# Identity products between the column scores of an eight-core Sinkhorn attention block

### Which function is being tuned?

```python
h = concatenate([cls, patches @ W + b, txt], axis=1)          # (64, 274, 192)
scores = einsum('bhsd,bhtd->bhst', q, k) / sqrt(D)            # q, k from layernorm(h)
for _ in range(3):
    u = log_mu - logsumexp(scores + u[:, None] + v[None, :], -1) + u
    v = log_mu - logsumexp(scores + u[:, None] + v[None, :], -2) + v
attn = exp(scores + u + v) * s                                 # the plan
h = h + layernorm(ctx @ Wo + bo + hidden)                      # ctx = attn @ v
h = h + W1 @ gelu(W0 @ layernorm(h) + b0) + b1
```

### Which lines change?

Behind the column scores 3, 5, 7 and so on to 25 of each image (twelve of the 27) TensorE multiplies the 128 x 128 f32 identity by itself. The result goes to columns 384 to 511 of `sums_bank`, which nothing else writes or reads. There is no wait and no signal on it.

```diff
+SPARE = 512 - P
...
+            def keep_busy(image, k):
+
+                if live(image) and k > 1 and k % 2:
+                    nc.tensor.matmul(sums_bank[:, SPARE:SPARE + P], ident[:], ident[:], start=True,
+                                     stop=True)
+
             def one_pass(it):
...
                 for k in range(2):
                     score_tile(it + 2, COLUMNS, k)
+                    keep_busy(it + 2, k)
                 ffn_down(it, 0)
                 context(it + 1, 0)
                 for k in range(2, 9):
                     score_tile(it + 2, COLUMNS, k)
+                    keep_busy(it + 2, k)
                 context(it + 1, 1)
                 for k in range(9, 13):
                     score_tile(it + 2, COLUMNS, k)
+                    keep_busy(it + 2, k)
                 ffn_down(it, 1)
                 for k in range(13, 17):
                     score_tile(it + 2, COLUMNS, k)
+                    keep_busy(it + 2, k)
                 values(it + 3, 1)
                 for k in range(17, 21):
                     score_tile(it + 2, COLUMNS, k)
+                    keep_busy(it + 2, k)
                 out_proj(it + 1, 0)
                 for k in range(21, 26):
                     score_tile(it + 2, COLUMNS, k)
+                    keep_busy(it + 2, k)
                 values(it + 3, 2)
                 score_tile(it + 2, COLUMNS, 26)
+                keep_busy(it + 2, 26)
```

### What did one profiled run look like?

How to read it: one execution, slowest core, us unless ns; L and a number is a source line. 1 busy time by engine, 2 the same in 40 slices (tenths; PEclk the granted TensorE clock), 3 DMA queues, 4 the chain that set the end, 5 groups by cost and what they waited for, 6 DMA issues and landing times.

```text
span 620.6 us, 13438 instructions; the slowest of 8 cores (605.1 to 620.6 us)
## 1 busy us (share of the span) xinstructions
PE 513.5 (83%) x4800; PEld 314.9 (51%) x4800; DVE 368.5 (59%) x1263; ACT 373.8 (60%) x1460; POOL 129.2 (21%) x208
## 2 busy tenths in 40 slices
PE   4457259985999989998999789989998799869956
PEld 3435015542665556655656465645555245525646
DVE  5443667466856688567755687488547753762150
ACT  0112557756668677867675777686676676663312
POOL 3328639500040105010501041103100100011010
PEclk9777655799669999998799899995699569968978
DMA  7422130023002200221012201200111000000000
GB/s 173 108 78 52 36 90 6 6 62 90 3 5 59 73 27 6 73 60 39 6 51 64 57 5 45 72 18 3 38 54 42 2 3 26 18 3 15 29 0 28
DMA packets 33852, 25.19 MB, mean 41 GB/s; under 512 B 6449, under 2 KB 32314, under 8 KB 33786
## 3 DMA queue, kind: packets, MB, share of 16 engines
q1 hardware_dynamic: 33786, 24.34, 14.6%
HBM read 10.57 MB, written 2.81 MB: 22 GB/s over the span
## 4 chain that ended last, share of the span: by engine, by line
PE 48%; ACT 16%; SPq 10%; DVE 8%; DMA 7%; POOL 5%; issue 4%; ACTq 0%; DVEq 0%; POOLq 0%
PE score L685 10%; ACT G L1056 9%; PE sums_bank L700 7%; SPq L450 5%; PE work L849 5%; PE work L888 4%; DMA a_spread<-a_rows_dram 3%; PE work L873 3%; PE work L823 3%; ACT score L1056 3%; PE work L797 2%; PE sums_bank L710 2%; PE work L831 2%; POOL out_sb L560 2%; ACT PL L1056 2%
## 5 line engine op out<-in xcount | busy, mean ns | idle before, releaser
L1056 ACT ACTIVATE score<-score,neg_r 128x274 f32<-128x274 f32 x216 | 99.7, 463 | 108.3 <-DVE neg_r L1201 107.3
L685 PE MATMUL score<-k_stack,q_stack 96*128 96x274 bf16 (+1 forms) x384 | 99.6, 334 | 31.3 <-DMA k_stack<-qk_parts 19.1
L1056 ACT ACTIVATE G<-score,neg_c 128x274 f32<-128x274 f32 x216 | 102.2, 503 | 28.9 <-DVE neg_c L1201 16.6
L1201 DVE TENSOR_REDUCE neg_r<-score 128x1 f32<-128x274 f32 x216 | 85.5, 433 | 55.6 <-PE score L685 46.2
L1201 DVE TENSOR_REDUCE neg_c<-score 128x1 f32<-128x274 f32 x216 | 87.4, 438 | 21.1 <-PE score L685 13.9
L1056 ACT ACTIVATE PL<-score 128x274 f32<-128x274 f32 x216 | 82.8, 432 | 22.6 <-PE score L685 19.1
L685 PEld LDWEIGHTS score<-k_stack,q_stack 96*128 96x128 bf16 (+1 forms) x384 | 33.4, 104 | 84.2 <-ACT PL L1056 22.3
L685 PE MATMUL score<-q_stack,k_stack 99*128 99x274 bf16 x192 | 50.9, 316 | 25.5 <-ACT G L1056 20.8
L888 PE MATMUL work<-tok_w_sb,x_sb 128*128 128x192 f32 (+1 forms) x192 | 46.6, 409 | 16.6 <-DMA h_sb<-in_cls 9.1
L585 POOL TENSOR_TENSOR rstd_b<-mv_b,minus_half 128x3 f32<-128x3 f32 x8 | 7.1, 883 | 233.9 <-DVE mv_b L1356 233.9
L1056 ACT ACTIVATION_READ_ACCUMULATOR PL<-score 128x1 f32 x216 | 52.0, 241 | 0.0
(11 more groups left out here) (185 smaller groups left out, 925.7 us busy)
## 6 DMA issues: line engine op xcount, KB each, us to landing
x_sb<-in_x SPq DMA_DIRECT2D x8, 588.0 KB, 5.4
q_stack<-qk_parts SPq DMA_DIRECT2D x48, 72.0 KB, 2.7
k_stack<-qk_parts SPq DMA_DIRECT2D x48, 72.0 KB, 2.7
a_spread<-a_rows_dram SPq DMA_DIRECT2D x32, 68.5 KB
k_stack<-qk_parts SPq DMA_DIRECT2D x48, 36.0 KB, 2.1
q_stack<-qk_parts SPq DMA_DIRECT2D x48, 36.0 KB, 2.1
out_tokens<-out_sb SPq DMA_DIRECT2D x8, 192.0 KB
a_rows_dram<-a_row SPq DMA_DIRECT2D x8, 137.0 KB, 2.2
```

The source lines that it names most:

```text
L685: last = nc.tensor.matmul(score[ring][:, 0:S], still[:, h, P * c:P * c + P], move[:, h, 0:S], start=True, stop=True)
L1056: nc.scalar.activation(dst, score[ring][:, 0:S], ACT.Exp, accum_out=total[:, col:col + 1], **bias).then_inc(score_free[ring], 1)
L1201: nc.vector.tensor_reduce((neg_r, neg_c)[phase][:, col:col + 1], tile[:, 0:S], op=ALU.max, axis=AX_X, negate=True).then_inc(max_ready[phas ...
```

### What were the times without the change?

| | before |
|---|---|
| time, median of 3 | 625.75 us (625.5 to 625.78) |
| profiled execution | 622.3 us, span of core 7 620.6 us |
| spans of the 8 cores | 605.1 to 620.6 us |
| TensorE busy, core 7 | 513.5 us (83%), 4800 products |
| ScalarE busy | 373.8 us (60%) |
| VectorE busy | 368.5 us (59%) |
| granted TensorE clock, mean | 0.847 on core 7 |
| chain that ended last | PE 48%, ACT 16%, SPq 10%, DVE 8%, DMA 7% |

### What was expected?

Where the change acts, TensorE was not taken as the limit: column scores wait for ScalarE to free a bank. 12 us gained by the clock and 7 us lost to products made 5 us faster: 620.5 us, range 606 to 636 us.

### Did it help?

New time over old: 0.9884, so faster.

The kernel with the change took 619.49 us in the median (before 625.78 us in the same comparison); the ratio to before is 0.9884, 95% interval 0.9852 to 0.9916. It is 1.2% faster. The profiled execution took 617.98 us, with a span of 616.3 us on core 2.

The account below looks back on a forecast made before the run.

Parts of the forecast that it names:

- Where the gain lies: Clock falls in the waiting column stage and stays at 1.2 GHz into the plan stage; denser work may hold 2.4 GHz.
- That TensorE waits in the column stage and has room there: Column stage: 0.18 us idle before a 0.29 us score, until ScalarE has read a bank; products behind waiting scores fit in.
- The size of one product: Each added identity product on TensorE: 0.12 to 0.18 us at full clock, up to 0.3 us at half; all 96, 17 us.
- What of it lies on the path: Products that come when TensorE catches up after context and feed-forward products push the scores behind them: 7 us.
- The price of low clock: 0.25 us lost per us of low clock, below the 0.37 from two cores, as it is partly hidden behind ScalarE.
- How much low clock goes away: Denser column-stage work removes 50 us of core 7's 190 us at half clock, gaining 12 us.
- The strongest way to the other side: Column stage still waits, clock falls as before, products run partly at half clock in a full queue: about 634 us; slower 0.38.

### Why was the prediction right in its direction, and which steps missed?

The prediction said 620.5 us, 5 us faster, from 12 us gained by a higher clock and 7 us lost to the added products. Measured were 619.5 us and 6.3 us faster. Half clock means 1.2 GHz, full clock 2.4 GHz; a pass runs from the first column score of one image to that of the next; the mean core is the mean of the eight.

**The main cause: fewer spells at 1.2 GHz that begin among the column scores or right behind them.** Between the column scores of image 1 and those of image 6 the mean core spent 26.5 us at half clock instead of 51.2 us, and the stretch fell from 319.1 to 313.1 us. Up to the first plan scores of these five images 6 spells began on the eight cores instead of 31 (32 in a second trace of before). At full clock a pass of images 2 to 4 took 61.6 us both before and after, so nothing but the clock is faster there; 18 of the 24 passes ran without a spell instead of 10. With the same 96 products moved ahead of feed-forward products, the spells stayed (66 us) and the kernel took 646.0 us. With the products kept only for images 1 to 5, the stretch was 314.4 us with 28.6 us at half clock, and the kernel took 622.9 us. The Trainium skill states the mechanism in "TensorE: Matmul & The Clock Gate", section "What's actually happening": the default state is throttled, and activity releases the throttle. By that rule, the traces agree in part: all clock records stand at 0.5 or 1.0, and with more work in the column stage, where scores wait for ScalarE to free a bank, the clock fell there 4 times instead of 18. The section "A second HAM failure mode: psum-queue depth-cycling" of the same page describes such a case, TensorE idling for moments while it goes round the PSUM banks. Once down, though, the clock can stay there while TensorE is busy: from 432 to 436 us on core 7 before it was busy for 4.00 of 4.00 us at 0.50.

**Where the gain lies: missed.** The prediction let the low clock fall in the column stage and cost its time in the plan stage, where TensorE is full. The time went away ahead of the plan scores: from the last column score to the first plan score the five images took 40.4 us instead of 46.0 us, with 0.9 us at half clock instead of 18.4 us. The plan scores themselves took 70.9 us with 22.6 us at half clock, before 70.2 us with 22.8 us.

**That TensorE waits in the column stage and has room there: right.** A middle pass at full clock took 61.6 us before and 61.6 us after. The idle time in front of the column scores fell from 25.5 to 12.3 us on the slowest core.

**The size of one product: too small.** The prediction read a row of twelve f32 records as twelve products and came to 0.12 to 0.18 us each. An f32 product is two records, so that row held six, of 0.35 us each; an identity product occupies TensorE for 0.22 us, and all 96 for 21 us, not 17.

**What of it lies on the path: too large.** It said 7 us. The middle passes at full clock show no cost of twelve products. Such passes took 61.1 to 61.7 us in the kernels without products in them, so 0.5 us a pass, 4 us for all 96, could hide in that spread. An account by the clock of the stretch from image 1 to 6 leaves room for some: 24.7 us less at half clock x 0.37 = 9.1 us, and 6.0 us measured. But its first and last pass hold other work than the three that gave the 0.37, so these 3 us are not shown to be the products' cost.

**The price of low clock: too small in the middle, too large at the ends.** It took 0.25 us per us, as a compromise between 0.37 us, read from the spans of two cores, and almost nothing, read from two neighbouring passes of 64 us of which one had 8 and the other 28 us at half clock. That second reading was wrong: the passes do not hold the same work. The later one has 585 records of TensorE instead of 608, and on the one core that had no half clock in it it took 58.7 us, not 61.6. Over the 24 passes of images 2 to 4 the price is 0.37 us before, and 0.32 to 0.40 us in every other kernel measured. The Trainium skill, same page, section "HAM oscillation — how this bites in real kernels", counts half of the throttled time as lost; by that rule, an estimate, the 24.7 us would have been worth 12.3 us. The passes measured less, and the measurement decides; that other engines set the pace in part of them is the likely reason, not shown. With the products behind images 6 and 7 alone, 8 us at half clock went away in the last passes and the kernel took 629.1 us, ratio 1.0019, so there the price was nothing. That 0.25 us lies near what the two make together (9.1 us over 40 us of half clock is 0.23) is luck.

**How much low clock goes away: 50 us of 190 was said.** From trace to trace it was 40 us of 174 in the mean core. But both traces of before are low ones: its timed executions in the other comparisons average 186 to 189 us, the change's 135 us, so some 52 us went away, and the mean core gained 8 to 10 us. The slowest core, which sets the time, gained 6.3 us: it lay about 8 us above the mean of the eight cores with the change and about 6 us before. So the amount was about right; the place, the price and the cost on the path missed. That the sum came out near is in part luck: the smaller cost was offset by a slowest core that gained 2 to 4 us less than the mean core.

**The strongest way to the other side, that the clock falls as before, did not come** in the column stage, but it holds for the plan stage: 17 spells began among the plan scores of the five images, before 11, and 6 of the 24 passes of images 2 to 4 still had one. With a product behind every column score no low clock was left between the last column score and the first plan score of images 2 to 4 and still 6 to 8 us per image within the plan stage; that kernel took 630.6 us.

**What stays open.** The products of images 0, 6 and 7 give part of the gain, and it is not placed: with them alone the mean core gained 4.0 us over the timed executions (ratio 0.9939), with those of images 1 to 5 alone 5.6 us (0.9925). Products behind image 0 alone gave a ratio of 0.9946 (0.9904 to 0.9988), and their trace places about 1 us of it. The bf16 identity gave 0.9916; its trace is 5.6 us shorter up to the plan scores and 6.3 us longer in them, with 14.7 us more at half clock. And what about the products holds the clock is not shown: an f32 product with 32 of 128 rows in the same places took TensorE longer, had more half clock (90.5 us between image 1 and 6) and took 660.4 us. The spells wander between cores and passes from run to run, and one trace of each kernel is too few to place gains of half a per cent.

### What carries over to other kernels?

Where TensorE waits in one stage and is full behind it, look at the granted clock between the two: products without a use, put into the waits, can keep it up for what stands right behind (here 40.4 us instead of 46.0 us), though not for the stage after that. Price it by passes of the same work with and without a low spell, not by the mean clock: here half clock cost 0.37 us per us in the middle passes and nothing in the last ones. Put such products only where TensorE waits, and try the cheapest form: bf16 occupied 0.06 us where f32 occupied 0.22 us, and gave as much within the intervals. Compare the half clock of a trace with that of the timed executions before reading a small difference from it.

### What did the runs show of the hardware that was not expected?

- An f32 product with 32 of 128 rows is not cheaper but dearer between 99-row scores: 0.42 us to the next score at full clock instead of 0.22 us, and it starts 0.21 us behind the score instead of 0.13 us. The kernel took 660.4 us with it, and had 90.5 us at half clock in the middle passes instead of 26.5 us.
- A busy TensorE can run at half clock: three middle passes on one core of the kernel with its products ahead of feed-forward products had 64.3 to 64.4 of 68.2 to 68.3 us busy each, at a mean clock of 0.87.
- With more products in the column stage the clock fell less there and more often in the plan stage: of the spells of five images on eight cores, 31 began among the column scores or right behind them and 11 among the plan scores before, 6 and 17 with the change, 4 and 31 with a product behind every column score.
- The spells of half clock are not tied to a place. In two traces of the same kernel the same core had them in other passes, and in one of them the spans of its eight cores went from 605.1 to 620.6 us.
